# Values' products of a head pair made in one stretch, and turned probabilities held for five units

**Profile.** How to read it: one execution, slowest core, us unless ns; L and a number is a source line. 1 busy time by engine, 2 the same in 40 slices (tenths; PEclk the granted TensorE clock), 3 DMA queues, 4 the chain that set the end, 5 groups by cost and what they waited for, 6 DMA issues and landing times.

```text
span 932.8 us, 13300 instructions
## 1 busy us (share of the span) xinstructions
PE 890.5 (95%) x4767; PEld 710.1 (76%) x4767; DVE 553.3 (59%) x1511; ACT 464.0 (50%) x1182; POOL 239.0 (26%) x292
## 2 busy tenths in 40 slices
PE   7999999999858899999999999999998899999997
PEld 6677788887747677777877878778776688888886
DVE  5776652226867777777777777777776732232222
ACT  3322210002767888887888878888886200011000
POOL 3000403001445445345343454433531030000000
PEclk8999999999979999999999999999999999999999
DMA  9944320002201001111011110110200590001001
GB/s 306 372 197 186 136 97 1 0 1 100 76 0 46 20 27 46 46 46 35 12 47 46 46 46 1 46 46 27 70 25 1 239 426 12 0 1 46 1 1 45
DMA packets 17313, 68.15 MB, mean 73 GB/s; under 512 B 2080, under 2 KB 3632, under 8 KB 14432
## 3 DMA queue, kind: packets, MB, share of 16 engines
q1 hardware_dynamic: 17120, 66.94, 19.3%
q10 hardware_dynamic: 128, 0.37, 0.1%
HBM read 47.90 MB, written 19.40 MB: 72 GB/s over the span
## 4 chain that ended last, share of the span: by engine, by line
PE 84%; ACT 6%; DVE 5%; issue 2%; POOL 1%; DMA 1%; SPq 0%; DVEq 0%; POOLq 0%; ACTq 0%
PE bank L550 26%; PE bank L573 12%; PE bank L743 11%; PE bank L793 9%; PE bank L776 7%; PE bank L761 7%; ACT PR L996 2%; PE bank L706 2%; ACT SB L983 1%; PE bank L721 1%; PE bank L723 1%; PE bank L722 1%; PE bank L724 1%; PE bank L725 1%; PE bank L521 1%
## 5 line engine op out<-in xcount | busy, mean ns | idle before, releaser
L550 PE MATMUL bank<-XT,W 128*128 128x512 f32 x1056 | 252.5, 394 | 4.2 <-POOL W L409 2.6
L550 PEld LDWEIGHTS bank<-XT,W 128*128 128x128 f32 x1056 | 198.2, 189 | 48.1 <-issue 5.1
L996 ACT ACTIVATE PR<-PR,low 128x512 f32<-128x512 f32 (+3 forms) x256 | 142.3, 557 | 56.0 <-DVE low L1311 55.4
L867 ACT ACTIVATE S<-bank 128x512 f32<-128x512 f32 x44 | 26.3, 598 | 256.4 <-PE bank L550 256.4
L1121 DVE TENSOR_TENSOR H<-bank,S 128x512 f32<-128x512 f32 x44 | 30.4, 690 | 196.2 <-PE bank L550 196.2
L743 PE MATMUL bank<-KT,QH 128*128 128x512 f32 (+3 forms) x512 | 134.0, 343 | 2.3 <-DVE low L1311 2.3
L469 POOL TENSOR_TENSOR QF<-QF,SB 64x512 f32<-64x512 f32 x64 | 82.0, 1281 | 205.2 <-DVE SB L1300 202.7
L1311 DVE CUSTOM_DVE_ANT_0 PR<-bank,mask 128x512 f32<-128x512 f32 (+3 forms) x256 | 115.1, 485 | 8.8 <-PE bank L743 5.9
L761 PE MATMUL bank<-ident,PR 128*128 128x128 f32 x640 | 102.2, 275 | 9.0 <-DVE PR L1322 6.9
L573 PE MATMUL bank<-W,HH 128*128 128x512 f32 x352 | 109.8, 393 | 0.2 <-issue 0.2
L793 PE MATMUL bank<-WVO,OT 128*128 128x512 f32 x384 | 101.3, 401 | 1.2 <-DVE QF L1298 1.2
(11 more groups left out here) (111 smaller groups left out, 1132.3 us busy)
## 6 DMA issues: line engine op xcount, KB each, us to landing
w_scratch<-W SPq DMA_DIRECT2D x11, 1536.0 KB, 5.7
W<-w_scratch SPq DMA_DIRECT2D x11, 1536.0 KB, 19.7
PV<-in_pair_v SPq DMA_DIRECT2D x16, 576.0 KB, 3.9
WF<-in_ffn_w SPq DMA_DIRECT2D x10, 768.0 KB, 12.6
PQ<-in_pair_q SPq DMA_DIRECT2D x16, 448.0 KB, 4.7
out<-xres SPq DMA_DIRECT2D x2, 1024.0 KB, 4.2
xres<-in_x SPq DMA_DIRECT2D x4, 256.0 KB, 5.5
xres<-in_x SPq DMA_DIRECT2D x1, 1024.0 KB, 14.1
```

The source lines that it names most:

```text
L550: mm = pe.matmul(b[:], W[slot(j)][:, 2 * i + w, k * P:(k + 1) * P], XT[:, x, k, :], start=(k == 0 and w == 0 and x == 0), stop=(k == KD - ...
L996: nc.scalar.activation(PR[:, u % 4, i:i + N], PR[:, u % 4, i:i + N], ACT.Exp, bias=low[:, u % 4, q:q + 1], scale=-1.0, accum_out=sums[:, u ...
```

**Timings so far.**

| what | value |
|---|---|
| median of 3 runs | 937.17 us (935.69 to 938.99) |
| the profiled execution's own time | 934.55 us |
| its span in the trace | 932.8 us |
| PE (TensorE matmul) busy | 890.5 us, 95% |
| PEld (weight load) busy | 710.1 us, 76% |
| DVE (VectorE) busy | 553.3 us, 59% |
| ACT (ScalarE) busy | 464.0 us, 50% |
| POOL (GpSimd) busy | 239.0 us, 26% |
| chain that ended last | PE 84%, ACT 6%, DVE 5% |
| mean granted TensorE clock | 0.988 of full speed |

**Computes.**

```python
B, S, D = 2, 512, 512      # x is (2, 512, 512)
H, Q_RANK, KV_RANK = 32, 192, 64
NOPE, ROPE, VD = 128, 64, 128
...
def mla(x, Wq_a, q_a_ln_w, Wq_b, Wkv_a, kv_a_ln_w, Wkv_b, Wo):
    q = (rmsnorm(x @ Wq_a, q_a_ln_w) @ Wq_b).reshape(b, s, H, NOPE + ROPE).transpose(0, 2, 1, 3)
    ckv = x @ Wkv_a
    compressed, k_pe = ckv[..., :KV_RANK], ckv[..., KV_RANK:]
    kv = (rmsnorm(compressed, kv_a_ln_w) @ Wkv_b).reshape(b, s, H, NOPE + VD).transpose(0, 2, 1, 3)
    k_nope, v = kv[..., :NOPE], kv[..., NOPE:]
    ...                                    # rotary on the 64 rope columns of q and on k_pe
    scores = jnp.einsum('bhqd,bhkd->bhqk', qf, kf) * (NOPE + ROPE) ** (-0.5)
    scores = jnp.where(causal, scores, jnp.finfo(scores.dtype).min)
    probs = jax.nn.softmax(scores, axis=-1)
    o = jnp.einsum('bhqk,bhkd->bhqd', probs, v)
    return o.transpose(0, 2, 1, 3).reshape(b, s, H * VD) @ Wo

def ffn(x, ...):                            # hidden width 1376, LoRA of rank 16 on each weight
    return lora(silu(lora(x, gate)) * lora(x, up), down)

x = x + 0.5 * ffn(layernorm(x), ...)
x = x + mla(layernorm(x), ...)
x = x + 0.5 * ffn(layernorm(x), ...)
return x
```

**Patch.** The values' products of both sequences of a pair are made one behind the other at the end of step u = 4k+2, from u = 6 on, behind the value weights, which move there from u = 4k; the last pair's first sequence and its value weights are done at the end of step u = 64, and its second sequence behind the loop, as before. So a turned probability is read up to four units after it was made, and PT holds five units in place of three. The products of the second sequence go to a bank of the ring (a new use, "val"), those of the first stay in bank 5. Output products start at u = 12 in place of 10.

```diff
@@ -58,10 +58,11 @@
         work.append(("turn", u // 4 + 2))
     if u % 4 == 0 and u // 4 + 1 < N_PAIRS:
         work.append(("absorb", u // 4 + 1))
-    if u % 4 == 0:
-        work.append(("wvo", u // 4 - 1))
-    if u % 2 == 0 and 4 <= u:
-        work.append(("values", (u - 4) // 2))
+    if u % 4 == 2 and 6 <= u:
+        work.append(("wvo", (u - 6) // 4))
+        work += [("values", (u - 6) // 2), ("values", (u - 4) // 2)]
+    if u == UNITS:
+        work += [("wvo", N_PAIRS - 1), ("values", N_PB - 2)]
     if u % 2 == 1 and (u + 3) // 2 < N_PB:
         work.append(("queries", (u + 3) // 2))
     return work
@@ -69,8 +70,9 @@
 
 FIRST = 2
 STEPS = range(FIRST, FIRST + UNITS)
-OUT_AT = 10
-RING_USES = {"turn": (), "absorb": ("ab",), "wvo": ("wvo",), "queries": ("q0", "q1"), "values": ()}
+OUT_AT = 12
+PT_RING = 5
+RING_USES = {"turn": (), "absorb": ("ab",), "wvo": ("wvo",), "queries": ("q0", "q1"), "values": ("val",)}
 
 
 def out_of(u):
@@ -78,14 +80,20 @@
     return (u - OUT_AT) if OUT_AT <= u else None
 
 
+def uses_of(work, i):
+
+    return () if work == "values" and i % 2 == 0 else [(n, i) for n in RING_USES[work]]
+
+
 def ring_uses():
 
     before = [("absorb", 0), ("absorb", 1), ("queries", 0), ("queries", 1), ("queries", 2)]
-    uses = [(n, i) for work, i in before for n in RING_USES[work]]
+    uses = [use for work, i in before for use in uses_of(work, i)]
     for u in STEPS:
         if out_of(u) is not None:
             uses.append(("out", out_of(u)))
-        uses += [(n, i) for work, i in fills(u) for n in RING_USES[work]]
+        uses += [use for work, i in fills(u) for use in uses_of(work, i)]
+    uses += uses_of("values", N_PB - 1)
     uses += [("out", n) for n in range(out_of(STEPS[-1]) + 1, GROUPS * TT)]
     return uses
 
@@ -165,7 +173,7 @@
             QH = sb("QH", [P, 2, 2, SEQ], F32R, att)
             QL = sb("QL", [P, 2, 2, SEQ], F32R, att)
             PR = sb("PR", [P, 4, 1280], F32, att)
-            PT = sb("PT", [P, 3, 1280], F32, att)
+            PT = sb("PT", [P, PT_RING, 1280], F32, att)
 
         s_x = [sem(f"s_x{t}") for t in range(CT + 1)]
         s_lp_in = sem("s_lp_in")
@@ -273,7 +281,7 @@
         ring = ring_uses()
 
         frees = {"ab": (s_ablo, 1, 1), "wvo": (s_wvolo, 1, 1), "q0": (s_rope, 3, 1), "q1": (s_rope, 3, 2),
-                 "out": (s_xadd, 1, 1)}
+                 "out": (s_xadd, 1, 1), "val": (s_otlo, 1, 1)}
 
         def q_bank(*use):
             return bank[6 + ring.index(use) % 2]
@@ -286,6 +294,9 @@
             name, i = ring[n]
             done, per_use, count = frees[name]
             pe.wait_ge(done, per_use * i + count)
+
+        def v_bank(pb):
+            return q_bank("val", pb) if pb % 2 else bank[5]
 
         block = ctx.enter_context(nc.Block())
 
@@ -765,16 +776,19 @@
 
                 def values(pb):
                     b = pb % 2
-                    if pb >= 1:
-                        pe.wait_ge(s_otlo, pb)
+                    o = v_bank(pb)
+                    if b == 1:
+                        q_bank_free(pe, "val", pb)
+                    elif pb >= 2:
+                        pe.wait_ge(s_otlo, pb - 1)
                     for k in (0, 1, 3, 2):
                         for h in range(2):
                             if k != 3:
 
                                 pe.wait_ge(s_pt, 3 * (2 * pb + 1) + (1, 2, 3)[k])
                             i, N = TURNED[k][2], SEQ - k * P
-                            mm = pe.matmul(bank[5][64 * h:64 * h + 64, k * P:SEQ], CV[:, 4 * b + k, :],
-                                           PT[:, (2 * pb + h) % 3, i:i + N], start=(k == 0), stop=(k == 2),
+                            mm = pe.matmul(o[64 * h:64 * h + 64, k * P:SEQ], CV[:, 4 * b + k, :],
+                                           PT[:, (2 * pb + h) % PT_RING, i:i + N], start=(k == 0), stop=(k == 2),
                                            skip_group_check=True)
                     mm.then_inc(s_pv, 1)
 
@@ -1001,13 +1015,13 @@
                     m = 3 * u + n
                     act.wait_ge(s_tr, m + 1)
                     i, N = (0, 512, 1024)[n], TURNED_N[n]
-                    nc.scalar.copy(PT[:, u % 3, i:i + N], bank[3 + m % 2][:, 0:N]).then_inc(s_pt, 1)
+                    nc.scalar.copy(PT[:, u % PT_RING, i:i + N], bank[3 + m % 2][:, 0:N]).then_inc(s_pt, 1)
 
                 def values_hi(pb):
                     act.wait_ge(s_pv, pb + 1)
                     p, b = pb // 2, pb % 2
                     nc.scalar.copy(OT[:, p // PAIRS % 2, QT4 * b:QT4 * (b + 1), 0, p % PAIRS, :],
-                                   bank[5][:].rearrange("p (t n) -> p t n", t=QT4)).then_inc(s_othi, 1)
+                                   v_bank(pb)[:].rearrange("p (t n) -> p t n", t=QT4)).then_inc(s_othi, 1)
 
                 work_of = {"absorb": absorbed, "wvo": value_weights, "queries": swapped, "values": values_hi}
 
@@ -1327,7 +1341,7 @@
                     dve.wait_ge(s_othi, pb + 1)
                     p, b = pb // 2, pb % 2
                     tiles = OT[:, p // PAIRS % 2, QT4 * b:QT4 * (b + 1)]
-                    nc.vector.tensor_tensor(tiles[:, :, 1, p % PAIRS, :], bank[5][:].rearrange("p (t n) -> p t n", t=QT4),
+                    nc.vector.tensor_tensor(tiles[:, :, 1, p % PAIRS, :], v_bank(pb)[:].rearrange("p (t n) -> p t n", t=QT4),
                                             tiles[:, :, 0, p % PAIRS, :].bitcast(F32), ALU.subtract).then_inc(s_otlo, 1)
 
                 def add_out(n):

```

**Outcome.** Run time went up by 0.8%.

The changed kernel took 944.02 us (median, 943.95 to 946.79), the kernel before 937.07 us beside it: a ratio of 1.008 with an interval of 1.0054 to 1.0105, so slower, by 5 to 10 us. (The ratio is not that of the two medians alone, which is 1.0074, or 6.95 us.) The profiled execution of it took 944.0 us, at a mean granted clock of 0.987, where the kernel before had 0.988.

What follows compares the result with a forecast made beforehand. The prediction took TensorE, without idle time in the steady attention (28.85 us per pair), as the bound. Its terms, -4.5 + 6 + 0.5 = +2 us, gave 939 us, range 933 to 944.

Steps and rivals of the forecast that it cites:

- One visit to the 64-column products costs about 0.3 us per pair: Steady attention: dropping one of two visits per pair to 64-column products saves 0.3 us, 4.5 us over about 15 pairs.
- The exit: Leaving the 64-column visit: first two scores take 0.58 us, against 0.45 us behind the queries' products; 0.13 us of cost.
- The step u = 4k becomes too short for VectorE, and TensorE waits: Shortened step u = 4k: TensorE waits for VectorE's normalization 0.35 to 0.5 us once per pair, about 6 us.
- The two late output products cost 0.5 us net: Ends of the attention loop: two more output products at the end, two fewer where it fills, about 0.5 us lost.
- The other way out: Steady pairs: VectorE's chain starts a little earlier, the wait vanishes, 0.45 us per pair is kept: 931.5 us.

**Why the prediction missed.**

The measured outcome has two causes. In the steady pairs TensorE, which had no idle time there, now waits once per pair for a normalization that VectorE finishes no earlier than before: 0.65 us lost against 0.27 us saved. With the turning moved behind 0.89 us of TensorE's other work at that place, and nothing else altered, the time fell from 1.008 to 1.002 of the kernel before, about 5.7 us; the same move gave the kernel before, which has no such wait, 1.2 us. And the two output products that moved behind the loop cost 3.3 us (ratio 1.0035) when they alone were moved in the kernel before.

- **One visit to the 64-column products costs about 0.3 us per pair: right in size, the working only in part.** The rows give 0.27 us (6.40 us of absorbing, value weights and values before, 6.13 after). Of it 0.12 us is that the absorb products no longer lead into such a visit (0.93 us to the next row before, 0.81 after), and 0.15 us lies in the products themselves. The exit, which I counted as saved if not in full, was not saved at the step u = 4k: the first two scores behind the 64-column products took 0.56 us to the next row (557.10 to 557.66), and behind the absorb products, which use all 128 columns, they take 0.55 (557.18 to 557.73). My comparison, 0.45 us, was of scores behind the queries' products. The Trainium skill, TensorEngine Tiling (Array Packing), Key Properties, says that a change of the tiling mode drains TensorE. The trace does not speak against it, but how much of the 0.27 us is that drain no run here shows: going from the transposes to the absorb products (0.21 us) also takes longer than going to the queries' products (0.13 us).
- **The step u = 4k becomes too short for VectorE, and TensorE waits: right in kind, too small in size.** I put the wait at 0.35 to 0.5 us, about 6 us in all. It is 0.65 us. The place, what TensorE waits for and the end of VectorE's chain, 6.5 us into the step in both kernels, were as forecast. What I had wrong is when TensorE gets there: I let the absorb products end 0.95 us after their start (553.00 to 553.95), while 0.93 us was the distance to the value weights behind them and held the entry into the 64-column products; without it they take 0.81 us. So TensorE is ready for the turning at 554.60 (553.00 + 0.81 + 0.79 for the scores) and not at 554.8, which is 0.54 us ahead of 555.14, the end of the normalization. The transposes start 0.05 us behind that end and their row reaches 0.05 us further: 0.64 us. So a pair lost 0.40 us (period 29.25 against 28.85 us) where my terms left 0.1.
- **The two late output products cost 0.5 us net: wrong, the largest miss in proportion.** I assumed that the first steps of the loop would be shorter by nearly what they no longer did. Moved alone, the two products took 2.7 us behind the loop, and the loop up to u = 16 gave back 0.06 us. Steps 10 and 11 got 1.6 us shorter and the rest there went into waits for ScalarE's copies and VectorE's normalization (1.34 and 0.87 us idle); step 12 then lost 1.3 us, as its output product waits for VectorE (0.81 us idle). The kernel before had such waits in the steps ahead (1.12, 0.86 and 0.91 us at 308.22, 312.71 and 321.53), and I gave them no weight.
- **The other way out, that VectorE's chain would start earlier and the wait vanish: did not happen.** Its start hangs on ScalarE's copies of the queries' products, which did not move against the step's start.
- **The total.** I forecast 939 us, with a range from 933 to 944; it was 944.02, just outside. My sum had +2 us where 7.0 us were measured between the medians and 9.2 us between the traces' attention parts. Of these 9.2 us, 4.0 are the ten steady pairs. Of the 4.4 us behind u = 56, 2.7 are the late products; 1.3 of the other 1.6 us went away when the transposes were moved (81.84 against 80.58 us), with the wait near the end of the loop falling from 1.38 to 0.52 us, so most of it belongs to the same wait. Up to u = 16 the same move gave back 0.55 of the 0.79 us. The 0.4 and 0.2 us that are left were not taken apart.

The rival, that the long stretch of values' products, the ring bank or the five held units cost the time, fell for the steady pairs: with only the value weights put back all three were still there and the period was 28.88 us, and with the transposes moved it was 28.72 us.

One way to take the wait away failed. With the normalization put earlier on VectorE the kernel took 960.19 us, and the kernel before with the same move 962.25 us, so the times of this pair say nothing of the change; the trace showed what pins the normalization (below).

**What to carry to other kernels.**

When work is gathered from several steps of a software pipeline into one, the step that it leaves gets shorter for one engine only: ask which other engine's chain in that step was covered by it, and compare the end of that chain with the new place of its reader, to a tenth of a microsecond. A visit that costs 0.27 us is not worth a wait of 0.65 us. Where the waiting work can change places with independent work of its own engine, the wait can go, as it did here in the steady pairs. Work that is moved from the start of a loop to its end is charged at the end, and need not be paid back at the start if the pipeline waits on other engines there: here 0.06 of 2.7 us came back.

**What the runs showed of the hardware.**

VectorE's normalization (tensor_scalar, SBUF to SBUF, float32) was held up while GpSimd added (tensor_tensor, also from SBUF to SBUF). With the normalization moved ahead of the residual addition in the changed kernel, its first instruction started at 535.90, within GpSimd's two additions (534.55 to 537.17), and lasted 1.365 us, where the shortest of its form took 0.285 us, so that starting 0.9 us earlier gained nothing. Without the move the same instruction started 0.36 us ahead of the end of the additions and lasted 0.435 us. The Trainium skill, SBUF — State Buffer, Who interferes with whom, says that VectorE in a 2-port mode, which tensor_scalar can enter, and GpSimd share a pair of ports that one instruction holds whole while the other blocks. The trace agrees in the end of the held instruction, 0.10 us behind that of GpSimd with the move (535.90 + 1.365 against 534.55 + 2.62) and 0.07 us without it (527.88 + 0.435 against 525.60 + 2.64); that the instruction was in such a mode no run here shows.

The idle time that a page of the profile prints before a matmul understated the loss: 0.42 to 0.47 us were printed where the distance between starts had grown by about 0.65 us.
